# Another order for weight loads, constants and statistics in the first slots of a graph attention and expert kernel

## What was changed

ScalarE issues the six small weight loads, the two for the first transposes with a semaphore of their own. It then does an exponential on a constant. GpSimd makes 5 constants ahead of its first slot and 19 at the end of slot 2, with a second semaphore `late` for their users. VectorE divides the copies of the derived matrices into three parts, takes the statistics of group 1 in slot 0, and splits w1f at the end of slot 2. TensorE and ScalarE wait for `pair` and `uv` (setup_dve 7) at their first use only.

```diff
@@ SyncE
-                if n == 0:
-                    for dst, src in ((w_sb[:], g_w), (a12_sb[:], g_a12), (a_sb[:, 0:1], g_a1), (a_sb[:, 1:2], g_a2),
-                                     (w2v[:, 0:C], g_w2), (bg[0:1, :], f_bg.rearrange("(o e) -> o e", o=1))):
-                        sp.dma_start(dst, src, allow_slow_non_contiguous=True).then_inc(gat_loaded, 16)
                 if n == 1:
-                    sp.wait_ge(consts, 24)
+                    sp.wait_ge(consts, 5)
@@ GpSimd: half, ones_row, far and wg stay first, the rest goes to late_consts
+            pool.wait_ge(consts, 5)
+            def late_consts():
+                nc.gpsimd.memset(before[:], 0.0).then_inc(late, 1)
...
+                pool.wait_ge(late, 19)
+                pool.dma_start(rows[NE * REGION:NE * REGION + P, :], padrow[:]).then_inc(pad0_sent, 16)
...
                 number(t)
+                if t.n == 2:
+                    late_consts()
@@ TensorE
             pe.wait_ge(ident_ok, 2)
-            pe.wait_ge(gat_loaded, 16 * 6)
+            pe.wait_ge(ga_loaded, 16 * 2)
             nc.tensor.transpose(ps[:, 0, 0:P], w_sb[:], ident[:])
             nc.tensor.transpose(ps[:, 0, P:2 * P], a12_sb[:], ident[:]).then_inc(setup_pe, 1)
-            pe.wait_ge(consts, 24)
+            pe.wait_ge(consts, 5)
             pe.wait_ge(setup_dve, 2)
+            pe.wait_ge(gat_loaded, 16 * 4)
...
-            pe.wait_ge(setup_dve, 7)
@@ in t_g of TensorE, and in a_gT of ScalarE
+                if g.n == 0:
+                    pe.wait_ge(setup_dve, 7)
@@ ScalarE
-            act.wait_ge(setup_dve, 7)
+            for dst, src in ((w_sb[:], g_w), (a12_sb[:], g_a12)):
+                act.dma_start(dst, src).then_inc(ga_loaded, 16)
+            for dst, src in ((a_sb[:, 0:1], g_a1), (a_sb[:, 1:2], g_a2), (w2v[:, 0:C], g_w2),
+                             (bg[0:1, :], f_bg.rearrange("(o e) -> o e", o=1))):
+                act.dma_start(dst, src, allow_slow_non_contiguous=True).then_inc(gat_loaded, 16)
+            act.wait_ge(consts, 5)
+            nc.scalar.activation(warm[:], half[:], ACT.Exp).then_inc(act_warm, 1)
@@ VectorE
-                if filling:
+                if t.n == 0:
                     d_stats(t)
                     d_aggr(t)
-                    if t.n == 0:
-                        weights()
-                    if t.n == 2:
-                        split_w1()
+                    weights(0)
+                    d_stats(Group(1, 1))
+                    d_aggr(Group(1, 1))
+                    weights(1)
+                if t.n == 1:
+                    d_norm(t)
+                    weights(2)
+                    d_mask(t)
+                    return
+                if t.n in (2, 3):
+                    d_stats(t)
+                    d_aggr(t)
...
                 d_gate(t, 6)
+                if t.n == 2:
+                    split_w1()
```

More of the change, by code:

```diff
@@ L110, in build @@
         half = sb("half", [P, TPG])
+        warm = sb("warm", [P, TPG])
         first = sb("first", [P, NE])
@@ L209, in bank @@
             return ps[:, b, :].rearrange("p (t c) -> p t c", t=TPG)
-        gat_loaded, w_loaded, bd_loaded, wd_loaded = (sem(n) for n in ("gat_loaded", "w_loaded", "bd_loaded", "wd_loaded"))
+        ga_loaded, gat_loaded, w_loaded, bd_loaded, wd_loaded = (sem(n) for n in (
+            "ga_loaded", "gat_loaded", "w_loaded", "bd_loaded", "wd_loaded"))
         w1_parts = sem("w1_parts")
         ident_ok = sem("ident_ok")
-        consts = sem("consts")
+        consts, late = sem("consts"), sem("late")
+        act_warm = sem("act_warm")
         setup_pe, setup_dve = sem("setup_pe"), sem("setup_dve")
@@ L316, in load @@
                     sp.dma_start(xb[:, g.ring], x_g[g.n]).then_inc(x_in[g.ring], 16)
-                if isinstance(g.n, int) and g.n == 0:
-                    load_weights(0)
                 if isinstance(g.n, int) and g.n == 2:
@@ L351, in _ @@
                                     pattern=[[-1, P]], channel_multiplier=1).then_inc(ident_ok, 1)
-            nc.gpsimd.memset(before[:], 0.0).then_inc(consts, 1)
-            nc.gpsimd.memset(ones_bf[:], 1.0).then_inc(consts, 1)
+            nc.gpsimd.memset(half[:], -0.5).then_inc(consts, 1)
+            nc.gpsimd.memset(ones_row[:], 1.0).then_inc(consts, 1)
             nc.gpsimd.memset(far[:], 0.0).then_inc(consts, 1)
-            nc.gpsimd.memset(ones_row[:], 1.0).then_inc(consts, 1)
-            nc.gpsimd.memset(half[:], -0.5).then_inc(consts, 1)
@@ L357, in _ @@
[L357 to L362, removed]
@@ L363, in _ @@
-            nc.gpsimd.iota(tok_i[:], pattern=[[P, TPG]], base=0, channel_multiplier=1).then_inc(consts, 1)
             nc.gpsimd.memset(wg[:], 0.0).then_inc(consts, 1)
-            nc.gpsimd.memset(hot[:], 0.0).then_inc(consts, 1)
-            pool.wait_ge(consts, 14)
+            pool.wait_ge(consts, 4)
             nc.gpsimd.affine_select(out=far[:], in_=far[:], compare_op=ALU.not_equal, fill=NEG / SLOPE, base=0,
                                     pattern=[[-1, P]], channel_multiplier=1).then_inc(consts, 1)
-            nc.gpsimd.affine_select(out=before[:], in_=before[:], compare_op=ALU.is_ge, fill=1.0, base=0,
-                                    pattern=[[-1, P]], channel_multiplier=1).then_inc(consts, 1)
@@ L372, in _ @@
[L372 to L384, removed]
+            pool.wait_ge(consts, 5)
+            def late_consts():
+                nc.gpsimd.memset(before[:], 0.0).then_inc(late, 1)
+                nc.gpsimd.memset(ones_bf[:], 1.0).then_inc(late, 1)
+                nc.gpsimd.memset(upto[:], 1.0).then_inc(late, 1)
+                nc.gpsimd.memset(padrow[:], 0.0).then_inc(late, 1)
+                nc.gpsimd.iota(first_i[:], pattern=[[-1, NE]], base=NE, channel_multiplier=0).then_inc(late, 1)
+                nc.gpsimd.iota(carry_i[:], pattern=[[REGION, NE]], base=0, channel_multiplier=0).then_inc(late, 1)
+                nc.gpsimd.iota(part_i[:], pattern=[[0, 1]], base=0, channel_multiplier=1).then_inc(late, 1)
+                nc.gpsimd.iota(tok_i[:], pattern=[[P, TPG]], base=0, channel_multiplier=1).then_inc(late, 1)
+                nc.gpsimd.memset(hot[:], 0.0).then_inc(late, 1)
+                nc.gpsimd.iota(tile_i[:], pattern=[[1, NT]], base=0, channel_multiplier=0).then_inc(late, 1)
+                pool.wait_ge(late, 10)
+                nc.gpsimd.affine_select(out=before[:], in_=before[:], compare_op=ALU.is_ge, fill=1.0, base=0,
+                                        pattern=[[-1, P]], channel_multiplier=1).then_inc(late, 1)
+                nc.gpsimd.affine_select(out=upto[:], in_=upto[:], compare_op=ALU.is_ge, fill=0.0, base=0,
+                                        pattern=[[1, NE], [-1, NE]], channel_multiplier=0).then_inc(late, 1)
+                nc.gpsimd.iota(padrow[:, TOKEN:TOKEN + 1].bitcast(I32), pattern=[[0, 1]], base=TOKENS,
+                               channel_multiplier=0).then_inc(late, 1)
+                nc.gpsimd.tensor_copy(first[:], first_i[:]).then_inc(late, 1)
+                nc.gpsimd.tensor_copy(carry[:], carry_i[:]).then_inc(late, 1)
+                nc.gpsimd.tensor_copy(region0[:], carry_i[:]).then_inc(late, 1)
+                nc.gpsimd.tensor_copy(part_f[:], part_i[:]).then_inc(late, 1)
+                nc.gpsimd.tensor_copy(tok[:], tok_i[:]).then_inc(late, 1)
+                nc.gpsimd.tensor_copy(tile_no[:], tile_i[:]).then_inc(late, 1)
+                pool.wait_ge(late, 19)
+                pool.dma_start(rows[NE * REGION:NE * REGION + P, :], padrow[:]).then_inc(pad0_sent, 16)
@@ L620, in t_rank @@
                 after(pe, S["hot_ok"], g)
+                if g.n == 0:
+                    pe.wait_ge(late, 19)
                 after(pe, S["pos_ok"], g, 1)
@@ L721, in a_gT @@
                 after(act, S["g_ps"], g)
+                if g.n == 0:
+                    act.wait_ge(setup_dve, 7)
                 after(act, S["lg_ps"], g, 2)
@@ L849, in _, with weights @@
             V = nc.vector
[L850 to L861, removed]
+            def weights(k):
+                if k == 0:
+                    dve.wait_ge(setup_pe, 1)
+                    V.tensor_copy(wT[:], ps[:, 0, 0:P]).then_inc(setup_dve, 1)
+                    V.tensor_copy(a12T[:], ps[:, 0, P:2 * P]).then_inc(setup_dve, 1)
+                if k == 1:
+                    dve.wait_ge(setup_pe, 2)
+                    V.tensor_copy(a12wT[:], ps[:, 1, 0:C]).then_inc(setup_dve, 1)
+                    V.tensor_copy(uv[:], ps[:, 1, 256:258]).then_inc(setup_dve, 1)
+                    V.tensor_copy(w2v[:, C:C + 1], ps[:, 1, 257:258]).then_inc(setup_dve, 1)
+                    V.tensor_copy(bg[:], ps[:, 1, 320:320 + NE]).then_inc(setup_dve, 1)
+                if k == 2:
+                    dve.wait_ge(setup_pe, 3)
+                    V.tensor_copy(pair[:], ps[:, 2, 0:C]).then_inc(setup_dve, 1)
+                    dve.wait_ge(setup_dve, 7)
             def split_w1():
@@ L1036, in d_gate @@
```

(2 more changed lines are left out.)

## The computation

```python
f = layernorm(x)
h = f @ W
logits = (h @ a_1)^T + h @ a_2 + (h @ a_12) @ h^T
e = where(adj > 0, leaky_relu(logits, 0.2), -9e15)
x = x + elu(f @ W_1 + (softmax(e) @ f) @ W_2)
f = layernorm(x)
H = gelu(f @ W1 + b1)                  # 128 -> 512
probs = softmax(H @ Wg + bg)
e = argmax(probs)
x = x + probs[e] * (H @ Wd[e] + bd[e])
```

## Baseline

| | before |
|---|---|
| median of 3 runs | 682.2 us |
| profiled execution | 683.18 us, span 681.4 us |
| granted TensorE clock, mean | 0.97 |
| PE busy | 603.5 us (89%) |
| DVE busy | 512.5 us (75%) |
| ACT busy | 461.0 us (68%) |
| POOL busy | 404.7 us (59%) |

### One profiled run, no edit

How to read it: one execution, slowest core, us unless ns; L and a number is a source line. 1 busy time by engine, 2 the same in 40 slices (tenths; PEclk the granted TensorE clock), 3 DMA queues, 4 the chain that set the end, 5 groups by cost and what they waited for, 6 DMA issues and landing times. The chain is left out here.

```text
span 681.4 us, 16076 instructions
## 1 busy us (share of the span) xinstructions
PE 603.5 (89%) x4170; PEld 497.9 (73%) x4170; DVE 512.5 (75%) x2132; ACT 461.0 (68%) x972; POOL 404.7 (59%) x553
## 2 busy tenths in 40 slices
PE   3879999999999999999999761499999999999993
PEld 2657777777777777777777540399999999899993
DVE  4688999999999999999999736356565655555651
ACT  1559999999999999999999851354545454535350
POOL 5132776767676767677676555035656565555566
PEclk9989999999999999999999976699999999999997
DMA  5531312121212213131210012213232333232320
GB/s 144 149 84 33 91 52 87 57 83 60 81 62 60 83 48 91 53 91 53 87 56 25 26 33 64 64 42 84 75 83 78 81 79 79 71 80 73 81 57 29
DMA packets 66346, 47.84 MB, mean 70 GB/s; under 512 B 9144, under 2 KB 60856, under 8 KB 66259
## 3 DMA queue, kind: packets, MB, share of 16 engines
q1 hardware_dynamic: 56626, 29.15, 16.1%
q0 software_dynamic: 8480, 17.13, 7.9%
q10 hardware_dynamic: 1152, 0.54, 0.3%
HBM read 29.13 MB, written 18.17 MB: 69 GB/s over the span
## 5 line engine op out<-in xcount | busy, mean ns | idle before, releaser
L424 POOL DMA_INDIRECT rows<-rowb,desti x128 | 140.3, 1096 | 105.3 <-DVE desti L1096 74.0
L838 ACT ACTIVATE hT<-ps,b1f 128x512 f32<-128x512 f32 x136 | 92.2, 690 | 121.0 <-PE ps L571 120.3
L451 POOL DMA_INDIRECT out<-xb,desti x136 | 132.6, 975 | 49.7 <-issue 49.1
L690 PE MATMUL ps<-wd,hT 128*128 x1088 | 126.9, 275 | 0.0
L690 PEld LDWEIGHTS ps<-wd,hT 128*128 128x128 f32 x1088 | 124.2, 192 | 0.1
L569 PE MATMUL ps<-xT_hi,w_hi 128*128 128x512 f32 x264 | 115.0, 436 | 7.2 <-ACT xT_hi L778 3.0
L571 PE MATMUL ps<-xT_lo,w_hi 128*128 128x512 f32 x264 | 105.8, 401 | 0.0
L570 PE MATMUL ps<-xT_hi,w_lo 128*128 128x512 f32 x264 | 105.7, 400 | 0.0
L787 ACT ACTIVATE hT<-ps,b1f 128x512 f32<-128x512 f32 x128 | 81.1, 693 | 1.4 <-PE ps L571 0.9
L1193 DVE TENSOR_TENSOR xT_lo<-ps,xT_hi 128x512 fp32r<-128x512 f32 x34 | 23.5, 691 | 66.0 <-PE ps L658 58.4
L569 PEld LDWEIGHTS ps<-xT_hi,w_hi 128*128 128x128 f32 x264 | 50.8, 192 | 23.5 <-issue 6.0
(11 more groups left out here) (147 smaller groups left out, 1345.1 us busy)
## 6 DMA issues: line engine op xcount, KB each, us to landing
rowb<-rows SPq DMA_DIRECT2D x132, 66.0 KB
xb<-x SPq DMA_DIRECT2D x32, 256.0 KB, 2.9
adjb<-adj SPq DMA_DIRECT2D x32, 256.0 KB, 3.3
out<-xb,desti POOLq DMA_INDIRECT x136, 2.3
rows<-rowb,desti POOLq DMA_INDIRECT x128, 2.3
bd<-L_ffn_bd SPq DMA_DIRECT2D x1, 512.0 KB, 5.6
rows<-padrow ACTq DMA_DIRECT2D x4, 66.0 KB, 1.8
rows<-padrow SPq DMA_DIRECT2D x4, 66.0 KB, 2.0
```

What stands on the lines that cost most here:

```text
L424: nc.gpsimd.indirect_dma_start(rows[:, :], bass.IndirectOffsetOnAxis(desti[:, g.ring, b:b + 1], 0), rowb[:, g.ring, b, :], None, bounds_ch ...
L451: nc.gpsimd.indirect_dma_start(out_rows[:, :], bass.IndirectOffsetOnAxis(ctok[:, q.ring, b:b + 1], 0), cout[:, q.ring, b, :], None, bounds ...
L690: m = nc.tensor.matmul(bank(B_Y + q.two)[:, b, :], chT[:, q.two, h, b * P:(b + 1) * P], wd[:, bass.ds(w * (NCH * C) + h * C, C)], start=(h ...
L838: nc.scalar.activation(chT[:, q.two, h, :], ps[:, B_CHID + h, :], ACT.Gelu, bias=b1f[:, h:h + 1]).then_inc(C_["hid"], 1)
```

## Forecast, written ahead of the run

The prediction took a latency chain, not an engine, to bound the kernel until group 0 passed its first stages. 2.9 us (normalisation) and 1.3 (table) made 4.2; 4.2 - 1.1 + 1.1 = 4.2 gave 677.8 us, range 674.8 to 680.6 (8 in 10).

## Measured

Change in run time: +0.25%.

The changed kernel takes 683.96 us (median of 19 runs, 681.63 to 685.45), the kernel before 682.02 us (19 runs, 680.71 to 683.47). The ratio is 1.0025, with a 95% interval of 1.0016 to 1.0034: slower by 1.9 us, a small difference but a real one. The profiled execution of the changed kernel is the slowest of its 19, so what its trace counts may be more than the median execution has.

What follows compares the result with a forecast made beforehand.

Steps and rivals of the forecast that it cites:

- fill idle time: GpSimd's constants moved to slot 2: claimed to fill idle time, with no term of their own in the sum.
- Time won in the fill should reach the end: Whole kernel: from about 46 us TensorE runs without gaps, so time won in the fill should reach the end.
- The start of the normalisation of group 0: VectorE in the fill: normalisation near 8.3 instead of 11.19, 2.9 us earlier; copies into wT and a12T near 5.5.
- The table load, 1.3 us: ScalarE ahead of group 0's fT copy: table loaded with the early exponential while ScalarE is idle, 1.3 us more won.
- The split of w1f gives 1.1 us back: VectorE, end of slot 2: split now precedes group 3's statistics and group 2's normalisation, which TensorE awaits; 1.1 us lost.
- The wait for x of group 4 takes up the 1.1: VectorE's 1.10 us wait for x of group 4: x lands 4.2 us earlier, so the wait absorbs the split's 1.1.
- the 4.2 forecast: Total lead expected to reach the end: 4.2 - 1.1 + 1.1 = 4.2 us.
- The strongest way to the other side: Fill: two queues' loads collide, x of groups 0 and 1 late, VectorE's head start lost, split's 1.1 stays: 683.5 us.

## Review

### Why the prediction was wrong

The prediction was 677.8 us and faster; measured are 683.96 us against 682.02, slower by 0.25% (interval 0.16 to 0.34%).

**The main cause: GpSimd's constants in slot 2, called free because they "fill idle time".** They do fill idle time, but this part of the change alone makes the kernel take 684.74 us against 681.68 (ratio 1.0056, interval 1.0038 to 1.0074). With it, the second of the four scatters that GpSimd issues for each group takes 980 ns instead of 969 through nearly the whole of stage 1. GpSimd's small addition behind the scatters, the first step of the second layernorm's scale, then comes some 15 ns later and is mostly held up by the mask that VectorE makes from adj at the same moment: in the two traces 18 of 24 such additions are blocked with the change (0.58 to 0.76 us instead of 0.22) and 6 before, most of the slots behind them last 11.8 instead of 11.6 us, and 24 slots take 282.25 instead of 279.52 us. With the mask put 0.8 us earlier in VectorE's order no addition is blocked, the 24 slots take 277.4 us, and the changed kernel takes 680.40 us against 682.26 for the kernel before. That GpSimd's part brings the loss and that the collision costs it is shown; that the 11 ns of the scatter are the link between the two fits all the traces but was not tried alone, and why the scatter becomes slower is open. Neither 16 bytes of tile addresses (980 ns and 684.04 us with the addresses of before) nor the length of GpSimd's program by one instruction (980 ns, 683.86 us) explains it.

**"Time won in the fill should reach the end."** This step failed for the same reason. It took the steady state for fixed because TensorE ran "without gaps" from 46 us on. It did not: in the kernel before it waits in every slot for VectorE's softmax, 12.0 us in 23 waits between 90 and 360 us, 0.46 to 0.48 us in most slots and 0.62 to 0.64 in the long ones; with the change it is 13.7 us. So what holds up GpSimd and VectorE reaches TensorE, and the trace of before already had two kinds of slots, 11.59 and 11.8 us, that the prediction didn't look at.

**The start of the normalisation of group 0, estimated near 8.3 us, so 2.9 us earlier.** It came at 10.02 instead of 11.19, 1.2 us earlier. The copies into wT and a12T, put near 5.5, did come at 5.73 and 5.94. But the estimate left out a wait for the four smaller loads behind them in ScalarE's queue: the first derived matmul waited until 8.06 us for the last of them, where the kernel before started it at 6.74. With ScalarE's loads but without GpSimd's part that was 6.85, and with the loads left in SyncE's queue the matmul started at 6.70. In the whole change SyncE issues the next weights from 2.96 us on instead of 5.67; that these crowd the small loads fits the rows but was not tried alone.

**The table load, 1.3 us.** The size was right: with ScalarE's part alone fT is copied 1.2 us earlier. But the exponential isn't needed for it. With VectorE's part alone, which also takes away the wait at the head of ScalarE's program, the table is loaded by 2.09 us.

**The split of w1f gives 1.1 us back.** Right: the transposes of group 2 wait 1.40 us for VectorE instead of 0.32, and the lead shrinks from 1.82 to 0.76 us in that slot.

**The wait for x of group 4 takes up the 1.1.** The 1.10 us of waiting did go, but what it gave had been lost just before, for TensorE's clock was granted at its lower level from 28.1 to 31.5 us: eight pairs of matmuls that took 1.8 us before took 2.95, and at 36 us the changed kernel was 0.9 us behind (35.98 against 35.08 for the transposes of the softmax). VectorE's statistics of group 4 then came 0.3 us ahead (38.16 against 38.44). The lower level came back from 38.4 to 41.8, and in the kernel before from 42.8 to 46.2. At 55 us the lead was 1.2 us instead of the 4.2 forecast. The clock was not the same in other kernels with the same first four slots: with the changed kernel's unused tile taken out, or with its mask moved early from slot 4 on, TensorE kept the full level from 18.4 us on and was 3.1 and 3.35 us ahead of the kernel before at 55 us.

**The strongest way to the other side** was named as colliding loads and 683.5 us. The time is near the measured one, the mechanism is not, so that the number is near is luck: the loads did come late and the normalisation came 1.7 us later than forecast, but with the mask moved early the changed kernel has the same late loads (first derived matmul at 7.94 us) and is not slower than the kernel before with that move (680.40 and 681.24 us).

### What to carry to other kernels

Before a head start is carried through a steady state, list the lengths of its slots: two distinct values (here 11.6 and 11.8 us) can mean a race that a change ahead of it tips. Here it was worth more than the fill: moving one instruction brought 1.6 us in the kernel before and 4 us in the changed one. Look for the same small instruction with two durations, and for what the other engine of the pair VectorE and GpSimd runs at that moment. Take a change of several parts apart before it is kept or dropped: here one part costs 0.56%, one brings 0.3%, and their sum looked like a small loss.

### What the runs showed of the hardware

- Ten nanoseconds decide. In the nine traces with the mask at its old place (24 slots each) the addition on rowb was always blocked where the mask started less than 54 ns behind it and never where it started more than 60 ns behind; between 54 and 60 both happened. In the trace of before it was short from 56 ns on and blocked at 52 and less. A blocked addition ended 0.22 us after the mask, its own length, in 80 of 103 cases (0.28 to 0.29 in 18, 0.12 in 5). The price of losing is 0.36 to 0.54 us on GpSimd and about 0.2 us of the slot.
- An indirect DMA instruction of GpSimd, the second scatter of a group, had a length that is stable within a program (967 to 972 ns, or 979 to 982, in groups 1 to 24) and differs between programs with the same instructions there. The five kernels with GpSimd's part (the whole change, three variants of it, and the part alone) all have the longer one, the four kernels without it that keep GpSimd's program as it was and the kernel before the shorter one, and one more wait ahead of the slots gave 972.
- Nearly the same fill ran with and without stretches at TensorE's lower clock level: the order of the change shows two in the fill in two traces (the change, and the change with one wait less) and none in two (without the tile, and with the mask early), though in all four TensorE waits 1.39 or 1.40 us for VectorE at 25 us. At 55 us this is worth about 2 us (0.85 and 1.2 us ahead of the kernel before against 3.1 and 3.35), as much as the whole measured difference. Each of the four was traced once, so how often the same kernel goes either way is open.
